# A fused FFN, attention and FFN kernel: moved attention buffers, the last Q and K rotation on GpSimd inside the first group, and spare matmuls

### Which function is being tuned?

```python
x = x + 0.5 * ffn(layernorm(x), Wg, We, be)
x = x + attn(layernorm(x), Wq, bq, Wk, bk, Wv, bv, Wo, bo)
x = x + 0.5 * ffn(layernorm(x), Wg, We, be)

# ffn: 8 experts of 256x256, top 2 of softmax(x @ Wg), gates normalised
expert_out = einsum('th,ehd->etd', x, We) + be[:, None, :]
out = sum(gates[..., None] * expert_out[top_idx, tok, :], axis=1)

# attn: 16 heads of 16, rotary Q and K, causal
Q, K = rope(x @ Wq.T + bq), rope(x @ Wk.T + bk)
scores = where(causal, einsum('bhqd,bhkd->bhqk', Q, K) / sqrt(16), NEG_INF)
out = (softmax(scores) @ (x @ Wv.T + bv)) @ Wo.T + bo
```

### What was edited?

- New places in memory: W0 lies beside Vraw, W1, W2, V1 and O where the weights and rotary tables of phase A lie, W3 over the second accumulator, Q and K of groups 3 and 4 over the rotation's buffers. The waits follow the new places.
- `fill` takes 20 of group 0's maxima instead of 24, and its stages stand at other places. FIRST takes the other four and has a new order; its first score no longer waits for V.
- GpSimd rotates the last unit's Q (half in the fill, half after the first mask of group 0) and splits its low part; K's rotation and split, and the ScalarE copies of the high parts, move into group 0 as well. The memsets for groups 3 and 4 move into group 1.
- The first half of group 0's maxima is loaded before V is stored; Q and K of the last unit are stored in groups 0 and 1, and group 3 is loaded in group 1.
- `pe_filler` issues matmuls of 512 columns whose result nobody reads: 29 in the fill (FILLERS), 10 in the last group (SPARE).

```diff
@@ -103,7 +103,7 @@
 BANKS = 4
 HALF = MT // 2
 CARRY = 4
-FILL = [*range(HALF), "turn", *range(HALF, MT - 2 * CARRY)]
+FILL = [*range(HALF), "turn", *range(HALF, HALF + CARRY)]
 
...
@@ -150,8 +150,8 @@
 
 
 
-FIRST = ("mssmssmmmmwsmsswsmsosswwtsmmmmsmsssmmmmwwmmsmsmsmm"
-         "ssmmsssmossswsmssmssssmmsstwwssmmsswwssmmswsmssmss")
+FIRST = ("msmsmswwmmssmssosmssmmmsmmsssmmmtmmmmwmssmmwwmmmwmos"
+         "mmsssmssmsssmsswssmmswtsssmssmswmssswssmssmswssmmsws")
 STEADY = ("mssmsssmsmswwtsmsmsmommmssmmswwsmssmmmmsssmwsmms"
...
 
-TAIL_AT = {"stats": 0, "norm": 3, "hi": 7, "out_q": 8, "out_k": 8, "lo": 8, "out_v": 9, "turn": 10, "rs": 10,
-           "project_q": 12, "group_1": 13, "rotate_q": 13, "project_k": 14, "rotate_k": 14, "hi_q": 15,
-           "project_v": 15, "lo_q": 17, "lo_k": 18, "hi_k": 21}
+TAIL_AT = {"stats": 0, "rs": 0, "group_1": 0, "norm": 3, "turn": 11, "hi": 11, "lo": 12, "project_q": 16, "out_q": 16,
+           "project_k": 18, "rotate_q0": 18, "out_k": 19, "project_v": 20, "out_v": 20, "spread_v": 20}
+
+
+FILLERS = {4: 9, 8: 7, 11: 3, 12: 2, 16: 4, 18: 2, 20: 2}
 
...
 N_START, V_START = (23, 75), (83,)
+
+
+SPARE = {21: 1, 22: 3, 24: 1, 26: 2, 27: 2, 28: 1}
 
...
+        sums = lambda arena, n: arena.take(f"O{n}", [P, S])
         at, b, c0 = (Arena(nc, keep.at) for _ in range(3))
         m.rawE = at.take("rawE", [P, KC, E * D])
         m.rawsq = at.take("rawsq", [P, 4, KC, D])
         operands(b)
         m.Vraw = b.take("Vraw", [P, KT, D])
+        m.W = [weights(b, 0)]
         c.xT = [turned_parts(c0, f"xTc{h}") for h in range(2)]
         c.odd, c.acc = ([token_tiles(c0, f"{n}{h}") for h in range(2)] for n in ("oddc", "accc"))
...
 
-    def rotate(self, eng, own, t, p, signal):
+    def rotate(self, eng, own, t, p, signal, halves=(0, 1)):
 
         m, s = self.mem, self.a
         at = slice(p % 2 * UNIT, (p % 2 + 1) * UNIT)
         if p == 0:
             eng.wait_ge(s.consts, self.CONSTS)
         eng.wait_ge(s.qk_out, p * 4 + 2 * t + 2)
-        for e in range(2):
+        for e in halves:
             own.done(eng.tensor_tensor(m.prod[t][0][:], m.raw[t][0][:], (m.cos, m.sin)[e][:, at], ALU.mult))
...
         return {"rs": lambda p: self.pool_rs(pool, s.ln2, own, p),
+                "rotate_q0": lambda p: self.rotate(pool, own, 0, p, s.rot_q, (0,)),
+                "rotate_q1": lambda p: self.rotate(pool, own, 0, p, s.rot_q, (1,)),
+                "lo_q": lambda p: self.split_lo(pool, 0, p),
                 "rotate_k": lambda p: self.rotate(pool, own, 1, p, s.rot_k),
...
 
         for place, item in enumerate(FILL):
             for stage, at in TAIL_AT.items():
                 if at == place and stage in tail:
                     tail[stage](UNITS - 1)
+            filler(FILLERS.get(place, 0))
             if item == "turn":
                 turn(0, 0)
...
         if place == 0:
+            pe.wait_ge(self.a.acc_set, 2 * UNITS)
+        if place == 2:
             pe.wait_ge(self.a.v_out, 2 * UNITS)
-            pe.wait_ge(self.a.acc_set, 2 * UNITS)
         if place >= 3:
             kind, n = s.small[place - 3]
...
         self.sp_load_maxima(sp, g, 1)
-        if g < ALL_GROUPS - 3:
+        if g == 0:
+            self.sp_store_qk(sp, UNITS - 1, 0)
+        if g == 1:
+            self.sp_store_qk(sp, UNITS - 1, 1)
+            self.sp_load_qk(sp, 3)
+            self.sp_wait_projected(sp, UNITS - 1)
+        if 0 < g < ALL_GROUPS - 3:
             self.sp_load_qk(sp, g + 3)
         if g > 0:
...
+        own.done(pool.memset(self.mem.V1[n][:], 1.0))
         own.wait()
 
...
                 W = self.mem.W[r % SLOTS][:, :, c0:c0 + P]
                 pool.affine_select(out=W, in_=W, compare_op=ALU.is_ge, fill=0.0, base=0,
                                    pattern=[[0, HG], [1, P]], channel_multiplier=-1).then_inc(s.kept, 1)
-                if r == 3 and g == 0:
-                    self.pool_group_2(pool, own)
-                if r == 3 and 0 < g <= ALL_GROUPS - BUFFERS:
-                    self.pool_rows_again(pool, own, g - 1)
-                if r == 3 and g + 1 < ALL_GROUPS:
-                    self.pool_spread_v(pool, g + 1)
+                self.pool_behind(pool, own, tail, g, r)
+
+    def pool_behind(self, pool, own, tail, g, r):
+
+        if g == 0:
+            for stage in {0: ("rotate_q1",), 3: ("rotate_k",), 5: ("lo_q",), 7: ("lo_k",)}.get(r, ()):
+                tail[stage](UNITS - 1)
+            if r == 10:
+                self.pool_ones(pool, own, 1)
+                self.pool_spread_v(pool, 1)
+        if g == 1 and r in (0, 3):
+            pool.wait_ge(self.a.qk_stored, 128 * UNITS)
+            self.pool_rows(pool, own, 3 if r == 0 else 4)
+        if 0 < g <= ALL_GROUPS - BUFFERS and r == (9 if g == 1 else 3):
+            self.pool_rows_again(pool, own, g - 1, g * self.b.diag + sum(q[3] for q in self.b.plan[:r + 1]))
+        if 0 < g < ALL_GROUPS - 1 and r == (7 if g == 1 else 3):
+            self.pool_spread_v(pool, g + 1)
 
     def dve_max(self, dve, own, g, item):
...
                                scale=float(DK) ** -0.5).then_inc(s.exps, 1)
+                if g == 0 and h == HG - 1 and r in (4, 6):
+                    tail["hi_q" if r == 4 else "hi_k"](UNITS - 1)
             if kind == "turn":
                 self.act_turn(act, g + r, h)
...
                      m.NB[:, j].bitcast(F32).rearrange("p k t -> p (k t)"), m.ident[:]).then_inc(s.m_turned, 1)
+
+    def pe_filler(self, pe, to, n):
+
+
+
+        m = self.mem
+        for _ in range(n):
+            pe.matmul(to, m.We[0][:, 0, 0:P], m.We[0][:, 0, 0:512], start=True, stop=True)
 
     def pe_max(self, pe, g, item):
...
             pe.wait_ge(s.v_spread, g + 1)
+        if r == 0 and g == 0:
+            pe.wait_ge(self.a.v_out, 2 * UNITS)
         if kt == KEY_TILES[j][0] and (g > 0 or j > 0):
...
@@ -1356,6 +1398,8 @@
         s = self.b
         for place, (kind, r, k) in enumerate(s.orders[g]):
             front(place)
+            if g == ALL_GROUPS - 1:
+                self.pe_filler(pe, s.psM[:, 0:512], SPARE.get(place, 0))
             if kind == "score":
                 self.pe_score(pe, g, r, k)
...
@@ -1568,11 +1614,8 @@
             sp.wait_ge(a.ln2.xn_ready, 2 * UNITS - 2)
             sp.wait_ge(a.x1_stored[0], 16 * UNITS // 2)
             self.sp_load_qk(sp, 1)
-            self.sp_store_qk(sp, UNITS - 1, 0)
+            self.sp_load_maxima(sp, 0, 0)
             self.sp_store_v(sp, UNITS - 1)
-            self.sp_load_maxima(sp, 0, 0)
-            self.sp_store_qk(sp, UNITS - 1, 1)
-            self.sp_wait_projected(sp, UNITS - 1)
             self.sp_load_qk(sp, 2)
...
             self.fill(self.pe_tail(pe), lambda g, item: self.pe_max(pe, g, item),
-                      lambda g, j: self.pe_turn_maxima(pe, g, j))
+                      lambda g, j: self.pe_turn_maxima(pe, g, j), lambda n: self.pe_filler(pe, b.psS[1], n))
             n_stages, v_stages = self.pe_front(pe)
...
+                self.pool_ones(pool, own_b, 0)
+                self.pool_spread_v(pool, 0)
+
+            tail["spread_v"] = spread_v
             self.fill(tail, lambda g, item: None, lambda g, j: None)
-            self.pool_spread_v(pool, 0)
             n_stages, v_stages = self.pool_front(pool, own_c)
```

More of the change, by code:

```diff
@@ L257, in operands @@
             m.K.append(arena.take(f"Kop{len(m.K)}", [P, PAIRS, S], FR))
+        weights = lambda arena, n: arena.take(f"W{n}", [P, HG, 512])
+        with_ones = lambda arena, n: arena.take(f"V1{n}", [P, KT, HG, 2 * DK])
+        sums = lambda arena, n: arena.take(f"O{n}", [P, S])
         at, b, c0 = (Arena(nc, keep.at) for _ in range(3))
@@ L281, in place @@
         m.xn2 = token_tiles(at, "xn2")
[L282 to L290, removed]
+        m.W += [weights(b, n) for n in (1, 2)]
+        m.V1 = [with_ones(b, g) for g in range(2)]
+        m.O = [sums(b, n) for n in (1, 0)][::-1]
+        assert at.at == b.at
         at, b = Arena(nc, at.at), Arena(nc, at.at)
@@ L294, in place @@
         a.acc.append(token_tiles(at, "acca1"))
-        m.V1 = [b.take(f"V1{g}", [P, KT, HG, 2 * DK]) for g in range(2)]
+        m.W.append(weights(b, 3))
         assert at.at == b.at
-        at, b = Arena(nc, at.at), Arena(nc, at.at)
+        at, b, c0 = (Arena(nc, at.at) for _ in range(3))
         m.raw = [[at.take(f"raw{t}{e}", [P, UNIT]) for e in range(2)] for t in range(2)]
@@ L308, in place @@
         a.xn = token_tiles(at, "xna")
[L309 to L312, removed]
+        operands(b)
+        operands(b)
+        c.X = [token_tiles(c0, f"Xc{h}") for h in range(2)]
+        self.sums = H * (DK + 1)
+        self.whole, self.rest = self.sums // P, self.sums % P
+        m.OT = [c0.take(f"OT{h}", [P, self.whole + 1, UNIT]) for h in range(2)]
+        m.attn = token_tiles(c0, "attn")
+        m.aT = turned_parts(c0, "aT")
+        assert b.at == c0.at
+        c.xn = token_tiles(c0, "xnc")
+        assert c0.at <= at.at
```

(47 more changed lines are left out.)

### What did one profiled run look like?

How to read it: one execution, slowest core, us unless ns; L and a number is a source line. 1 busy time by engine, 2 the same in 40 slices (tenths; PEclk the granted TensorE clock), 3 DMA queues, 4 the chain that set the end, 5 groups by cost and what they waited for, 6 DMA issues and landing times.

```text
span 558.6 us, 8565 instructions; the slowest of 8 cores (550.0 to 558.6 us)
## 1 busy us (share of the span) xinstructions
PE 513.2 (92%) x2880; PEld 338.7 (61%) x2880; DVE 439.1 (79%) x1245; ACT 256.9 (46%) x593; POOL 190.8 (34%) x244
## 2 busy tenths in 40 slices
PE   1889999999976989999999999999799899999997
PEld 1568888888744454544444454544344678788885
DVE  4698997986959978999999989897413788787865
ACT  4430543313323147787878786878555331213000
POOL 7113364271886363343333313131123021302111
PEclk9999999999968579999999999999958999999999
DMA  7811015058686777253825351015100220201010
GB/s 203 200 39 44 33 45 182 14 175 127 196 181 120 176 102 85 44 93 46 167 49 88 52 86 22 2 23 156 22 0 6 57 79 3 74 2 38 2 47 29
DMA packets 28844, 43.41 MB, mean 78 GB/s; under 512 B 4280, under 2 KB 20512, under 8 KB 28032
## 3 DMA queue, kind: packets, MB, share of 16 engines
q1 hardware_dynamic: 28416, 42.76, 34.9%
q0 software_dynamic: 384, 0.10, 0.1%
HBM read 25.58 MB, written 16.91 MB: 76 GB/s over the span
## 4 chain that ended last, share of the span: by engine, by line
PE 66%; DVE 18%; POOL 4%; issue 4%; DMA 3%; ACT 3%; SPq 2%; POOLq 0%; DVEq 0%
PE ps_upper L492 20%; PE ps_lower L492 15%; DVE ps_lower L1220 10%; PE ps_upper L1351 9%; PE ps_upper L1335 9%; PE ps_lower L1321 7%; POOL Qop L1143 2%; DMA rawE<-in_L_ffn_We_dram 2%; ACT W L1284 2%; PE ps_lower L480 1%; PE ps_lower L1429 1%; PE ps_upper L480 1%; DMA Qop<-mT 1%; DVE mx L1220 1%; POOL V L1166 1%
## 5 line engine op out<-in xcount | busy, mean ns | idle before, releaser
L1220 DVE CUSTOM_DVE_ANT_0 ps_lower<-ps_lower,mask 128x128 f32<-128x128 f32 (+7 forms) x256 | 186.7, 786 | 29.0 <-PE ps_lower L1321 28.1
L1284 ACT ACTIVATE W<-ps_upper 128x512 f32<-128x512 f32 (+3 forms) x384 | 160.1, 498 | 59.2 <-PE ps_upper L1335 58.3
L1321 PE MATMUL ps_lower<-Kop,Qop 64*128 64x512 f32 (+2 forms) x384 | 112.6, 408 | 11.8 <-DVE mx L1220 9.8
L1335 PE MATMUL ps_upper<-Qop,Kop 64*128 64x512 f32 (+2 forms) x384 | 116.6, 436 | 4.3 <-DMA Qop<-mT 2.9
L1203 POOL TENSOR_SCALAR_AFFINE_SELECT W<-W 128x512 f32<-128x512 f32 x64 | 40.6, 634 | 166.5 <-ACT W L1284 166.5
L1335 PEld LDWEIGHTS ps_upper<-Qop,Kop 64*128 64x128 f32 x384 | 60.0, 194 | 60.9 <-ACT W L1284 45.6
L492 PE MATMUL ps_lower<-We,xTa 128*128 128x512 f32 x384 | 94.3, 399 | 0.6 <-DVE We L425 0.6
L492 PE MATMUL ps_upper<-We,xTc 128*128 128x512 f32 x384 | 92.8, 398 | 0.0
L1351 PE MATMUL ps_upper<-W,V 128*32 128x512 f32 (+3 forms) x768 | 83.5, 525 | 1.6 <-POOL W L1203 0.8
L492 PEld LDWEIGHTS ps_lower<-We,xTa 128*128 128x128 f32 x384 | 71.8, 190 | 17.4 <-DVE We L425 1.0
L1321 PEld LDWEIGHTS ps_lower<-Kop,Qop 64*128 64x128 f32 x384 | 61.8, 197 | 33.8 <-DVE mx L1220 26.5
(11 more groups left out here) (140 smaller groups left out, 570.0 us busy)
## 6 DMA issues: line engine op xcount, KB each, us to landing
q_split<-part SPq DMA_DIRECT2D x16, 256.0 KB, 3.1
k_split<-part SPq DMA_DIRECT2D x16, 256.0 KB, 3.5
Qop<-q_split SPq DMA_DIRECT2D x16, 256.0 KB, 6.0
Kop<-k_split SPq DMA_DIRECT2D x16, 256.0 KB, 7.6
rawE<-in_L_ffn_We_dram SPq DMA_DIRECT2D x8, 256.0 KB, 7.6
x<-acca SPq DMA_DIRECT2D x4, 512.0 KB, 3.1
v<-V SPq DMA_DIRECT2D x4, 512.0 KB, 4.5
Qop<-q_split SPq DMA_DIRECT2D x16, 128.0 KB, 6.7
```

Of the source, the lines that this page charges most:

```text
L1220: dve.tensor_tensor_reduce(tile, tile, m.mask[:, S - w:S], 1.0, LOWEST, ALU.add, ALU.max, m.mx[:, column:column + 1]).then_inc(s.maxed, 1)
L1284: act.activation(m.W[r % SLOTS][:, HEADS[h], c0:512], self.small_bank("score", row * HG + h)[:, c0:512], ACT.Exp, scale=float(DK) ** -0.5) ...
L1321: ins = pe.matmul(s.psM[:, to:to + cols], m.Q[n][half_of(h), item // HALF, h % PAIRS, qt % 4 * P:(qt % 4 + 1) * P], m.K[n][half_of(h), h % ...
L1335: pe.matmul(self.small_bank("score", row)[:, c:512], K[half_of(head), head % PAIRS, kt * P:(kt + 1) * P], Q[half_of(head), j, head % PAIRS ...
```

### How long did it take before?

| | before |
|---|---|
| median of 3 runs | 563.17 us (559.79 to 564.38) |
| profiled execution | 560.41 us, span of its slowest core 558.6 us |
| spans of the 8 cores | 550.0 to 558.6 us |
| mean granted TensorE clock, core 5 | 0.949 |
| busy: TensorE, VectorE | 513.2 us (92%), 439.1 us (79%) |
| busy: ScalarE, GpSimd | 256.9 us (46%), 190.8 us (34%) |

### What was expected?

It took TensorE at half clock for long stretches, with VectorE setting the pace from 175 to 180 us. First transition 8.5 + 2.5 - 3 = 8, with 3.5 in the last group: 11.5 us off 563.2, predicted 552 us, range 544 to 560.

### Did it help?

Slower: a run takes 1.7% more time than it did.

| | before | after |
|---|---|---|
| median | 563.17 us | 572.42 us |
| ratio after/before, 95% interval | | 1.0172 [1.0135, 1.0208] |
| profiled execution, span of the slowest core | 560.41 us, 558.6 us | 571.50 us, 569.8 us |
| mean granted TensorE clock of that core | 0.949 | 0.961 |
| busy: TensorE, VectorE | 513.2, 439.1 us | 515.7, 430.3 us |

The kernel became 1.7% slower, although VectorE has 8.8 us less to do and TensorE's clock is higher. The medians in this document include executions in which one die ran at a lower clock; the ratios, and execution times that are given one by one, leave them out.

What follows compares the result with a forecast made beforehand.

Steps and rivals of the forecast that it cites:

- the earlier first scores: Start of attention: first scores, at 188 us before, can begin about 12 us earlier; only part of that gained.
- gave 3 back: First transition: 2 us lost to GpSimd's rotations and 1 us to spare matmuls that fall on busy time.
- the strongest way to end slower: GpSimd's rotations delay masks, weighted sums and group 3's store; clock falls, spare matmuls cost double: 569 us; slower 0.07.
- GpSimd's rotations as a cost: First group, between the triangle masks: product 1.29 us, half rotation about 4; 2 us taken back.
- the rival cause of the loss: Group 0: GpSimd's added work and new buffer places cost the time; moving the K store changes nothing above 2 us.
- The first transition: First FFN's end to attention's start, about 153 to 215 us: 8.5 + 2.5 - 3 = 8 us saved.
- The Q projection: Before attention: 5.39 us at half clock; matmuls put into the waits ahead of it save up to 2.7.
- The last group: Last attention group: some 13 us at half clock; full clock gives up to 6.5, less 2, of which 3.5 trusted.

### Why was the prediction wrong?

The prediction was 552 us, faster by 2%. The kernel took 572.4 us against 563.2, slower by 1.7%.

**The main cause: the order of the sync engine's queue.** The change put the store of the last unit's K behind a load that waits for the maxima of group 1. K's parts were ready at 214.8 us and the store was issued at 228.9 us. It also put the loads of Q and K for groups 3 and 4, 16 transfers, side by side ahead of the load of group 2's maxima. TensorE then waited 9.63 us for a mask that GpSimd could not reach while it waited for the store, and 6.14 us for those maxima; the kernel before has neither wait. With the store moved ahead of the load the kernel took 566.9 us; with group 4's load moved behind the maxima as well it took 556.8 us, 1.0% below the kernel before (ratio 0.9896 [0.9856, 0.9936]). With only the two loads put together in the kernel before, that one became 2.1% slower (ratio 1.0215 [1.0129, 1.0302]). Removing the two placements made the change a gain, half of the 2% foreseen, and adding one of them to the old kernel made a loss.

**The step that failed: a term that was missing from the sum.** The prediction took 8.5 us off the chain for VectorE's rotation and split of Q, 2.5 for the faster Q projection and the earlier first scores together, gave 3 back, and added 3.5 in the last group. It drew one gain from the diff of the sync engine, that the first maxima are loaded earlier. The moved store and the two loads were in the same diff and got no price; the runs put the two at 15.6 us (572.4 to 556.8). The rows that would have raised the question were there. In the sync queue of the kernel before, the loads for group 3 start at 206 us and those for group 4 at 233 us, with loads of maxima between them:

```profile
206.05 1.23 SPq L1083 DMA_DIRECT2D Qop<-q_split  x2
...
216.63 16.10 SPq L1098 DMA_DIRECT2D Qop<-mT  x8
232.78 1.23 SPq L1083 DMA_DIRECT2D Qop<-q_split  x2
```

The prediction did name the late store for group 3's operands as the strongest way to end slower, with 569 us, but put it down to GpSimd's rotations and gave it 7 in 100.

**GpSimd's rotations as a cost: not the main cause, their size not isolated.** The prediction gave 2 us back for them. They were the rival cause of the loss, and all of them are in the kernel that took 556.8 us. They do set the earliest time for the K store, as K's parts were ready at 214.8 us where the kernel before had stored them from 184.7, but in the changed kernel the parts then lay ready for 14 us. Nor did they hold TensorE up through the masks: from 180 to 225 us, on no core of the changed kernel or of the one with both placements mended (556.8 us), does TensorE wait longer than 0.4 us for a mask. What else they cost in group 0 no run separates from the other changes there.

**The first transition: right in direction, too large.** The prediction's sum had 8 us. The first maxima load came 12.4 us earlier (means over the cores), but at the next group's first load 4.5 us were left, and 6.0 us with the store moved ahead. In between the kernel with both placements mended takes 42.3 us where the one before took 34.3, with four more maxima, the rest of GpSimd's rotations and a low clock in that stretch; the shares of the three are open. The prediction also let the first scores begin about 12 us earlier than the 188 us of before; they began at 179.3, 8.7 us earlier, as the first maxima took 8.40 us to land. The work taken from VectorE was real (430.3 us busy for 439.1). TensorE's clock fell to 0.50 all the same: it had been busy 2.77 of 5 us from 175 us, with a wait of 2.23 us for those maxima, and was at 0.68 from 180 to 185 us and at 0.50 from 185 to 195.

**The Q projection: right.** It took 3.06 us instead of 5.39, and 5.30 with the 29 spare matmuls taken out, when the clock of 155 to 165 us went to 0.50. In the traces the 1.7 us that they gave at group 0's first maxima load were gone one group later: the means at group 1's are 208.5 us with and without them. Two executions without them took 570.1 and 571.9 us, where seven with them took 563.9 to 566.9, both with the K store moved ahead; the trace does not tie that difference to the stage of the projections. Whether the 29 matmuls gain time in the whole is open.

**The last group: mis-sized.** The prediction trusted 3.5 us to ten spare matmuls. They held the clock at 1.00 where it was 0.50 without them, but the kernel took 566.9 us with them and 566.6 without. By the traces, from the last load of maxima to the first of the last group's stores of sums, they bring 1.6 us. A likely reason, not tested, is that they take TensorE's own time: without them it is busy 4.49 and 4.92 of 5 us from 410 and 415 us.

### What carries over to other kernels?

A store or a load that moves on an in-order queue takes the waits of whatever stands ahead of it, so every moved transfer has to be read for two things: when its own input is ready, and what the entry in front of it waits for. A transfer of a few kilobytes that the critical engine needs goes ahead of bulk loads that nobody needs yet: here the order of the same transfers was worth about 10 us. Spare matmuls hold the clock, but whether that is time won is read at a marker one stage later and in the timed total, not at the matmuls that ran faster; here the ten of the last group held the clock and won nothing that the timing shows.

### What did the runs show of the hardware?

**Small transfers behind bulk ones.** Four rows of maxima, 4 KB each, landed 1.79 us after the last was issued when next to nothing else was under way (399.90 us in the kernel before; DMA share 0.01 from 390 to 400 us), and 10.84 us after it behind 16 loads of 128 to 256 KB (254.30 us in the changed kernel). The Trainium skill, DMA: Bandwidth & Descriptors, section "Queues, rings and completion order", states that on each DMA engine descriptors are consumed in ring order; by that rule rows issued behind loads wait for the loads. The traces agree, with 10.84 us behind the loads for 1.79 us without them. With GpSimd's memsets moved later in the changed kernel, TensorE waited 17.93 us for such rows, and the DMA share was 1.03 from 250 to 260 us.

**VectorE held up by GpSimd.** In the kernel before, three operations of VectorE with the same shape, two inputs in SBUF each, in the order of its timeline:

```profile
171.34 0.68 DVE L888 TENSOR_TENSOR prod<-raw,cos 128x512 f32<-128x512 f32 x1
172.06 1.81 DVE L893 TENSOR_TENSOR rot<-prod,prod 128x512 f32<-128x512 f32 x1
176.52 3.44 DVE L903 TENSOR_TENSOR part<-rot,part 128x512 fp32r<-128x512 f32 x2
```

GpSimd was idle until 172.03 us and ran its K rotation from there: the operation that began with it took 1.81 us, where the same operation two microseconds earlier (170.01 us) took 0.69, and the two splits 1.72 each. So 1.1 of the 8.5 us that the chain spent there were this hold-up. It is some 3 us ((1.81 - 0.69) + 2 x (1.72 - 0.69), an estimate) if a split alone takes as long as that operation, which no row shows: all eight of VectorE's splits on this core ran beside GpSimd's rotation, in 1.47 to 1.78 us. The Trainium skill, SBUF — State Buffer, section "SBUF: two separate sides", says that a VectorE operation with two SBUF inputs and a GpSimd operation that reads SBUF take a shared port pair in turn, each for its whole length; the trace agrees, as the rest of GpSimd's first operation (1.26 us from 172.06) and VectorE's own 0.69 make 1.95 us, near the 1.81. In the changed kernel, where VectorE no longer rotates, GpSimd's products took 1.26 to 1.28 us each, where two of the four of before took 1.71 and 1.74.
